# First attention: running sums of two of eight activations moved to GpSimd and VectorE, q scaled on GpSimd

**Trace summary.** The page is one execution under the profiler, slowest core; times in us unless marked ns, Lnnn a source line. Parts: engine busy times, 40 slices in busy tenths (PEclk is TensorE's granted clock), DMA queues, the critical chain, the costliest instruction groups (busy, mean ns, idle before and its releaser), DMA issues. The chain is left out here.

```text
span 2624.3 us, 44181 instructions
## 1 busy us (share of the span) xinstructions
PE 2030.2 (77%) x16596; PEld 1036.9 (40%) x16596; DVE 1809.6 (69%) x2939; ACT 1181.1 (45%) x2401; POOL 424.1 (16%) x576
## 2 busy tenths in 40 slices
PE   4367776973242978999996988898969798788898
PEld 3011111532121952333334322687634345555554
DVE  6588898655685568888864499433556688767665
ACT  3599999231000215777773422233624202146433
POOL 2000000010056132322221152111730000001100
PEclk9688888955576987999996787899979898998899
DMA  7631210000044642333210010222113324100000
GB/s 272 135 49 25 47 25 0 1 15 10 0 150 152 193 109 47 52 53 58 43 15 9 9 37 21 74 90 70 49 38 97 108 95 117 44 7 24 1 0 32
DMA packets 146752, 155.60 MB, mean 59 GB/s; under 512 B 53004, under 2 KB 122314, under 8 KB 146562
## 3 DMA queue, kind: packets, MB, share of 16 engines
q1 hardware_dynamic: 131912, 119.78, 17.6%
q0 software_dynamic: 12928, 25.47, 4.1%
q10 hardware_dynamic: 1728, 7.87, 0.7%
HBM read 87.37 MB, written 68.55 MB: 59 GB/s over the span
## 5 line engine op out<-in xcount | busy, mean ns | idle before, releaser
L381 ACT ACTIVATE a_E<-a_scores,a_nmax 128x512 f32<-128x512 f32 x512 | 343.7, 732 | 18.1 <-DVE a_nmax L340 17.7
L784 DVE TENSOR_REDUCE a_nmax<-a_first 128x2 f32<-128x1024 f32 x256 | 304.4, 1219 | 59.4 <-PE a_first L885 57.0
L866 ACT ACTIVATE a_E<-a_scores 128x512 f32<-128x512 f32 x512 | 287.8, 596 | 98.9 <-PE a_scores L898 96.4
L340 DVE TENSOR_REDUCE a_nmax<-a_scores 128x2 f32<-128x1024 f32 x256 | 300.5, 1218 | 33.1 <-PE a_scores L398 31.1
L398 PE MATMUL a_scores<-a_Vh,a_Kh 48*128 48x512 bf16 x512 | 111.8, 452 | 136.5 <-ACT a_E L381 104.7
L885 PE MATMUL a_first<-a_Kh,a_Qh 48*128 48x512 bf16 x512 | 180.1, 418 | 23.9 <-DVE a_nmax L784 17.2
L898 PE MATMUL a_scores<-a_Qh,a_Kh 51*128 51x512 bf16 x512 | 182.5, 391 | 14.0 <-ACT a_E L866 9.9
L920 PE MATMUL a_out<-a_E,a_V 128*32 128x256 f32 x2048 | 164.3, 394 | 0.0
L409 PE MATMUL a_out<-a_E,a_QS 128*32 128x512 f32 x1024 | 160.3, 704 | 2.6 <-DVE a_QS L350 2.6
L398 PEld LDWEIGHTS a_scores<-a_Vh,a_Kh 48*128 48x128 bf16 x512 | 24.7, 95 | 303.6 <-ACT a_E L381 228.6
L381 ACT ACTIVATION_READ_ACCUMULATOR a_E<-a_scores,a_nmax 128x1 f32 x512 | 128.7, 251 | 0.0
(11 more groups left out here) (466 smaller groups left out, 4452.8 us busy)
## 6 DMA issues: line engine op xcount, KB each, us to landing
f_up<-in_L_up SPq DMA_DIRECT2D x32, 256.0 KB, 3.4
slots<-zeros ACTq DMA_DIRECT2D x12, 640.0 KB, 15.1
a_rows_k<-a_parts SPq DMA_DIRECT2D x16, 384.0 KB, 3.4
a_Kh<-a_rows_k SPq DMA_DIRECT2D x16, 384.0 KB, 5.9
a_Vh<-a_rows_v SPq DMA_DIRECT2D x16, 384.0 KB, 9.8
a_Qh<-a_rows_q SPq DMA_DIRECT2D x32, 192.0 KB, 4.6
a_Kh<-a_rows_k SPq DMA_DIRECT2D x32, 192.0 KB, 5.0
f_xe<-slots SPq DMA_DIRECT2D x40, 128.0 KB, 2.0
```

Source lines behind the costliest of these rows:

```text
L340: v.tensor_reduce(nmax[:, rd % 2, r1, :, q], ps_s[u % 3][:], AX.X, ALU.max, negate=True).then_inc(S["max_ready"], 1)
L381: m = a.activation(E[:, u % NE, x], ps_s[u % 3][:, x], ACT.Exp, bias=nmax[:, rd % 2, r1, x, q:q + 1], accum_out=Z[:, rd % 2, r1, x, q:q + 1])
L784: v.tensor_reduce(out, ps_f[u % 2][:], AX.X, ALU.max, negate=True).then_inc(S["max_ready"], 1)
L866: a.activation(E[:, u % NE, x], ps_s[x][:], ACT.Exp, scale=SCALE).then_inc(S["exp_ready"], 1)
```

**Starting point.**

| | us |
|---|---|
| median of three runs | 2616.94 |
| lowest, highest | 2601.32, 2620.76 |
| profiled execution: its time, its span | 2626.89, 2624.3 |
| first attention (first to last exponential) | 96.3 to 455.9 |
| VectorE, ScalarE, TensorE busy, 276 to 366 us | 80.5, 87.3, 64.0 of 90 |
| granted TensorE clock, 276 to 366 us | 0.88 |

**Task.**

```python
x = L0_attn_x                                   # (8, 512, 128)
xn = _layernorm(x, axis=-1)
q = (x @ Wq + bq).reshape(b, h, dh, t)
k = (x @ Wk + bk).reshape(b, h, dh, t)
v = (x @ Wv + bv).reshape(b, h, dh, t)
attn = jnp.einsum('bhdt,bhds->bhts', k, v) * temperature
attn = jax.nn.softmax(attn, axis=-1)
out = jnp.einsum('bhdt,bhts->bhds', q, attn)
...
x = x + _L0_attn_ref(xn, ...) + _L0_ffn_ref(xn, ...)
```

**Change tried.** For the units with q = 1 the second exponential (x = 1) no longer accumulates its row sum. GpSimd halves those exponentials by three additions, 512 to 256, 128 and 64 elements, and VectorE reduces the 64 into Z with one instruction for both row blocks of the round, before the reciprocal. The multiplication of q by the reciprocals moves from VectorE to GpSimd, behind the fold of the fourth unit of the next round. TensorE's output step of a row block is cut into two steps of 256 columns, one after each unit's scores from unit 9 on instead of two steps of 512 columns a round from unit 8 on. Score buffers rotate across batches, and the batches are written out.

```diff
--- before.py
+++ after.py
@@ -304,7 +304,8 @@
         ps_s = [k.ps(f"a0_scores{i}", [128, 2, T]) for i in range(3)]
         ps_o = [k.ps(f"a0_out{i}", [128, T]) for i in range(2)]
         S = {n: g.sem(f"a0_{n}") for n in (
-            "zeroed", "scores_ready", "max_ready", "exp_ready", "scale_ready", "used", "added")}
+            "zeroed", "scores_ready", "max_ready", "exp_ready", "folded", "rz_ready", "scale_ready", "used", "added")}
+        fold = k.sb("a0_fold", [128, 2, 2, T // 2])
 
         def unit(u):
 
@@ -313,42 +314,39 @@
             r1, q = divmod(n, 2)
             return rd, i, 2 * rr + r1, r1, q
 
-        def batches(eng, body):
-
-            body(0, 0, False)
-            body(1, 1, True)
-            with eng.Fori(1, NB // 2) as i:
-                for s in range(2):
-                    body(i * 2 + s, s, True)
+        def batches(body):
+
+            for b in range(NB):
+                body(b, b % 2, b > 0)
+
+        def bank(b, u):
+            return ps_s[(b * NU + u) % 3]
 
         with nc.Block() as block:
             @block.sync
             def _(sp):
-                with sp.Fori(0, NB // 2 - 1) as i:
-                    for s in range(2):
-                        sp.wait_ge(S["scores_ready"], (i * 2 + s) * NU + NU)
-                        load(sp, i * 2 + s + 2, s)
+                for b in range(2, NB):
+                    sp.wait_ge(S["scores_ready"], (b - 1) * NU)
+                    load(sp, b, b % 2)
 
             @block.vector
             def _(v):
-                v.memset(QS[:], 0.0)
-                v.drain()
+                v.memset(QS[:], 0.0).then_inc(S["zeroed"], 1)
 
                 def row_max(b, u):
                     rd, i, r, r1, q = unit(u)
                     v.wait_ge(S["scores_ready"], b * NU + u + 1)
-                    v.tensor_reduce(nmax[:, rd % 2, r1, :, q], ps_s[u % 3][:], AX.X, ALU.max,
+                    v.tensor_reduce(nmax[:, rd % 2, r1, :, q], bank(b, u)[:], AX.X, ALU.max,
                                     negate=True).then_inc(S["max_ready"], 1)
 
-                def scale_q(b, rd):
-                    i, rr = divmod(rd, 2)
+                def invert(b, rd):
                     v.wait_ge(S["exp_ready"], b * NU + rd * 4 + 4)
-                    v.reciprocal(rZ[:, rd % 2], Z[:, rd % 2])
-                    v.drain()
-                    qs = QS[:, 2 * rr:2 * rr + 2].rearrange("c r (j y) -> c r j y", j=4)[:, :, :, 40 * i:40 * i + HD]
-                    qt = QT[:, b, 2 * rr:2 * rr + 2].rearrange("c r (j y) -> c r j y", j=4)[:, :, :, HD * i:HD * i + HD]
-                    v.tensor_tensor(qs, qt, rZ[:, rd % 2].rearrange("c r x q -> c r (x q)").unsqueeze(3).broadcast_to(
-                        [C, 2, 4, HD]), ALU.mult).then_inc(S["scale_ready"], 1)
+                    v.wait_ge(S["folded"], (b * NRD + rd + 1) * 2)
+                    v.tensor_reduce(Z[:, rd % 2, :, 1, 1], fold[:, rd % 2, :, 0:T // 8], AX.X, ALU.add)
+                    if b or rd >= 2:
+                        v.wait_ge(S["scale_ready"], b * NRD + rd - 1)
+                    v.drain()
+                    v.reciprocal(rZ[:, rd % 2], Z[:, rd % 2]).then_inc(S["rz_ready"], 1)
 
                 def add_out(b, s):
                     v.wait_ge(S["used"], b * NRD + NRD)
@@ -358,16 +356,52 @@
                 def body(b, s, has_prev):
                     for u in range(NU):
                         row_max(b, u)
-                        if u == 2 and has_prev:
-                            scale_q(b - 1, NRD - 1)
-                        if u % 4 == 2 and u > 4:
-                            scale_q(b, u // 4 - 1)
-                        if u == 9 and has_prev:
+                        if u == 3 and has_prev:
+                            invert(b - 1, NRD - 1)
+                        if u % 4 == 3 and u > 4:
+                            invert(b, u // 4 - 1)
+                        if u == 10 and has_prev:
                             add_out(b - 1, 1 - s)
 
-                batches(v, body)
+                batches(body)
+                invert(NB - 1, NRD - 1)
+                add_out(NB - 1, 1)
+
+            @block.gpsimd
+            def _(pool):
+                def fold_row(b, u):
+                    rd, i, r, r1, q = unit(u)
+                    f, e = fold[:, rd % 2, r1], E[:, u % NE, 1]
+                    pool.wait_ge(S["exp_ready"], b * NU + u + 1)
+                    if r1 == 0 and (b or rd >= 2):
+                        pool.wait_ge(S["rz_ready"], b * NRD + rd - 1)
+                    pool.tensor_tensor(f, e[:, 0:T // 2], e[:, T // 2:T], ALU.add)
+                    for n in (T // 4, T // 8):
+                        pool.drain()
+                        m = pool.tensor_tensor(f[:, 0:n], f[:, 0:n], f[:, n:2 * n], ALU.add)
+                    m.then_inc(S["folded"], 1)
+
+                def scale_q(b, rd):
+                    i, rr = divmod(rd, 2)
+                    pool.wait_ge(S["rz_ready"], b * NRD + rd + 1)
+                    qs = QS[:, 2 * rr:2 * rr + 2].rearrange("c r (j y) -> c r j y", j=4)[:, :, :, 40 * i:40 * i + HD]
+                    qt = QT[:, b, 2 * rr:2 * rr + 2].rearrange("c r (j y) -> c r j y", j=4)[:, :, :, HD * i:HD * i + HD]
+                    pool.tensor_tensor(qs, qt, rZ[:, rd % 2].rearrange("c r x q -> c r (x q)").unsqueeze(3).broadcast_to(
+                        [C, 2, 4, HD]), ALU.mult).then_inc(S["scale_ready"], 1)
+
+                def body(b, s, has_prev):
+                    for u in range(NU):
+                        if u % 2 == 1:
+                            fold_row(b, u)
+                        if u % 4 == 3:
+                            if u > 4:
+                                scale_q(b, u // 4 - 1)
+                            elif has_prev:
+                                scale_q(b - 1, NRD - 1)
+
+                pool.wait_ge(S["zeroed"], 1)
+                batches(body)
                 scale_q(NB - 1, NRD - 1)
-                add_out(NB - 1, 1)
 
             @block.scalar
             def _(a):
@@ -378,11 +412,12 @@
                         if u % 4 == 0 and (has_prev or rd >= 4):
                             a.wait_ge(S["used"], b * NRD + rd - 3)
                         for x in range(2):
-                            m = a.activation(E[:, u % NE, x], ps_s[u % 3][:, x], ACT.Exp,
-                                             bias=nmax[:, rd % 2, r1, x, q:q + 1], accum_out=Z[:, rd % 2, r1, x, q:q + 1])
+                            total = None if x and q else Z[:, rd % 2, r1, x, q:q + 1]
+                            m = a.activation(E[:, u % NE, x], bank(b, u)[:, x], ACT.Exp,
+                                             bias=nmax[:, rd % 2, r1, x, q:q + 1], accum_out=total)
                         m.then_inc(S["exp_ready"], 1)
 
-                batches(a, body)
+                batches(body)
 
             @block.tensor
             def _(pe):
@@ -390,44 +425,43 @@
                     rd, i, r, r1, q = unit(u)
                     if u == 0:
                         pe.wait_ge(rows_sem[s], (b - s) * 32 + 64)
-                    if u >= 3:
+                    if b or u >= 3:
                         pe.wait_ge(S["exp_ready"], b * NU + u - 2)
-                    elif u < 2 and has_prev:
-                        pe.wait_ge(S["exp_ready"], b * NU + u - 1)
                     for x in range(2):
-                        m = pe.matmul(ps_s[u % 3][:, x], Kh[64 * x:64 * x + KR, s, i + 4 * q, r * 128:(r + 1) * 128],
+                        m = pe.matmul(bank(b, u)[:, x], Kh[64 * x:64 * x + KR, s, i + 4 * q, r * 128:(r + 1) * 128],
                                       Vh[64 * x:64 * x + KR, s, i + 4 * q, :], start=True, stop=True)
                     m.then_inc(S["scores_ready"], 1)
 
-                def outputs(b, s, rd, r1):
+                def outputs(b, s, rd, part):
                     i, rr = divmod(rd, 2)
+                    r1, half = divmod(part, 2)
                     r = 2 * rr + r1
-                    if r1 == 0:
+                    cols = slice(half * (T // 2), (half + 1) * (T // 2))
+                    if part == 0:
                         pe.wait_ge(S["scale_ready"], b * NRD + rd + 1)
                     for j in range(4):
                         x, q = divmod(j, 2)
-                        m = pe.matmul(ps_o[s][32 * j:32 * j + 32, :], QS[:, r, 128 * j + 32 * i:128 * j + 32 * i + 32],
-                                      E[:, (rd * 4 + r1 * 2 + q) % NE, x],
-                                      start=(i == 0 and r == 0), stop=(i == 3 and r == R - 1))
-                    if r1 == 1:
+                        m = pe.matmul(ps_o[s][32 * j:32 * j + 32, cols],
+                                      QS[:, r, 128 * j + 32 * i:128 * j + 32 * i + 32],
+                                      E[:, (rd * 4 + r1 * 2 + q) % NE, x, cols],
+                                      start=(i == 0 and r == 0 and half == 0), stop=(i == 3 and r == R - 1),
```

(25 more changed lines are left out.)

**After the run.** Slower: a run takes 4.9% more time than it did.

The kernel after takes 2741.9 us in the median (2737.2 to 2772.0, ten runs), the kernel before 2620.1 beside it; the ratio is 1.0488, with an interval of 1.0451 to 1.0526. That is 122 us more, and outside the range that was forecast.

What follows compares the result with a forecast made beforehand. ScalarE paced the first attention at 5.62 us a round; a new chain through GpSimd's scale of q would make it 6.7. From 2605 us, +70 for 64 rounds and 10 for half clock were added; predicted 2697 us, range 2665 to 2728.

Steps and rivals of the forecast that it cites:

- this loop: First attention: unit 10's scores wait in TensorE behind GpSimd's fold and scale of q; exponentials 10 start at 4.2 us; +70 us.
- the time lost at half clock: First attention: phases with TensorE at half its clock double its 0.9 us in the chain; 10 us added.
- the round at full clock: First attention: exponentials 10 start at 4.2 us, units 10 and 11 take 2.5, so 6.7 us instead of 5.62.
- ScalarE saves 12 us of sum reads: First attention: two of eight sum reads dropped, 0.09 us each over 64 rounds, 12 us off ScalarE.
- VectorE comes out even: First attention: VectorE trades a multiply for a short reduction, about even.
- If nothing else moved, 2605 us: Whole kernel: the time with only the saved sum reads in the first attention, without the new chain.
- GpSimd delivers 1.9 us after the exponentials: First attention: three halvings at 1.4 us, with two drains and the multiply of 64 elements estimated at 1.9.
- Exponentials of two units take 2.5 us: First attention: units 10 and 11 take 2.5 us on ScalarE after exponentials 10 start at 4.2 us.
- The strongest way to the other side: First attention: GpSimd delivers within about 0.8 us of the exponentials, the 1.6 us of wait vanish, giving 2605 us.
- cutting the output steps in two costs TensorE time: First attention, rival from the experiments: halved output steps cost TensorE time and clock, busy 244 us against 160; no chance given.
- GpSimd has time to spare: First attention, rival from the experiments: GpSimd has slack, so two more additions leave 2740 us unchanged; no chance given.

**Why the prediction was wrong in size and right in cause.**

**The main cause of the 122 us is a wait in TensorE's in-order stream.** GpSimd scales q only behind its fold of the newest unit. TensorE has the output step that needs this scale in front of the scores of a later unit. So fold, scale, output step, scores, maximum and the exponentials of two units follow one another once a round: a round lasts 7.73 us in the mean where it was 5.62, in 62 rounds 131 us more. With the scale called ahead of the fold and nothing else changed the kernel took 2582.6 us instead of 2741.9; with TensorE's output steps two units later instead, 2585.2 us. The forecast named this loop, said slower by over 1%, and gave 2697 us; the upper end of its range, 2728, lies 14 us below the measured time. The wait was right; two terms of the sum were too small: the time lost at half clock, 10 us where it was 38, and the round at full clock, 6.7 us where it was 7.12. Either of them right would have moved the forecast by 28 or by 26 us, and a range of the same width around it would have reached 2742.

**ScalarE saves 12 us of sum reads, and VectorE comes out even: right, but hidden.** The exponential behind one without its sum starts 0.09 us earlier, and VectorE's short reduction takes 0.28 us where its multiplication took 0.23. In the kernel with the scale moved ahead a round takes 5.17 us in the median. Six exponentials at a pitch of 0.66 and two at 0.57 are 5.10 us of it, and VectorE repeats its four maxima and two small operations every 5.16 us. "If nothing else moved, 2605 us" was 22 us too high. From the first to the last exponential that kernel takes 332 us against 359 before, 27 us less where the saved reads are 12; the rest lies in other stages or in the spread of runs. With the stall gone TensorE also kept a clock of 0.97, where the kernel before had 0.86. How much of this is the clock, the steps of 256 columns or the batches written out was not tried.

**GpSimd delivers 1.9 us after the exponentials: nearly right.** From the start of the fold to the end of the scale it was 1.73 + 0.30 = 2.03 us, and 0.07 us more from the end of the exponentials to the start of the fold. The three halvings took 0.73, 0.46 and 0.32 us against the 0.70, 0.42 and 0.28 drawn as a straight line from additions of other stages. Between 256 and 128 elements that is (726 - 455) / 128 = 2.1 ns an element. The Trainium skill, GPSIMD Engine Reference, section "Elementwise — side-by-side cycle accounting", puts a two-input addition at about 2.6 cycles an element and 4497 ns for 2048 elements, by division 2.2 ns an element. The trace agrees with its 2.1 ns.

**Exponentials of two units take 2.5 us: too short.** The loop needs the end of the fourth exponential, not the point where a fifth could start: three starts 0.66 us apart and a last of 0.69 us are 2.69. That is 0.2 us a round, and another 0.2 lie in the leg before it: from the end of the exponentials that the fold waits for to the start of the next ones that wait for the scale it was 0.07 + 1.73 + 2.62 = 4.42 us instead of 4.2. A round at full clock is 7.12 us, where the forecast had 6.7; 0.42 x 62 = 26 us of the miss.

**Ten microseconds for half clock: far too small, and this is the larger of the two steps that failed.** By the forecast half clock doubles the 0.9 us of TensorE in a round. That was right: a round whose hand-over, the first output step behind the scale, runs at half clock takes 7.99 us, and one at full clock 7.12, 0.87 less. What was wrong is how often. Ten us are such rounds 11 times in 64, and the forecast gives no reason for so few. In the kernel after, 30 of 62 hand-overs fell at half clock and 8 between the levels, and most of the other rounds met the half clock further on. The mean round was 7.73 us, so the cost was 0.61 x 62 = 38 us. Some 2 us of them, by estimate, are VectorE's adds of seven finished batches, at the 0.27 us that one adds to a half-clock round. From 276 to 366 us the granted clock was 0.88 before and is 0.65 after, as the new stall leaves TensorE idle some 2 us of every round. That the clock followed from the stall is shown by the kernel with the scale moved ahead: the same matmuls in the same number of steps, and 0.97. The Trainium skill, TensorE: Matmul & The Clock Gate, section "What's actually happening", has it that the throttled state is the default and activity releases it. The trace agrees, with 0.68 in the loop with the stall and 0.97 without it.

**The sum.** For the loop the forecast had 70 us and 10 for the clock, 80. With 62 rounds it is 1.08 x 62 = 67, 26 for the longer full-clock round and 38 for the clock, 131 us, and the loop grew by 130. The loop began 1.4 us earlier than before, the last output steps add 6 and the next feed-forward 1.5; in the profiled pair the router of the next layer then gave 21 back by its clock, 0.50 before and 0.87 after, with unchanged code. With 1.4 us behind the router that leaves 117 us between the two spans; between the medians it is 122. What set the router's clock was not tried. Had the whole growth of the loop reached the medians, the miss would have been some 8 us larger: that it did not was no part of the forecast.

**The strongest way to the other side was the right one to name, but its figure was wrong.** It said that the wait vanishes when the scale comes within 0.8 us of the exponentials. By the forecast's own terms 0.8 + 0.53 + 0.39 + 1.22 + 0.2 is 3.1 us against the 2.6 of the other exponentials, a round of 5.6 us as before; the wait vanishes only at 0.3. The scale came at 2.1. In the kernel with the scale moved ahead it is done, in the round at 302 us, 0.5 us before the newest exponentials end, and that kernel takes 1.1% less than the kernel before (ratio 0.9892, 0.9835 to 0.9948).

**Rivals that fell.** One was that cutting the output steps in two costs TensorE time: with whole steps the kernel took 2804.3 us, 62 more, since the step stands in the loop and is twice as long. The other was that GpSimd has time to spare: two more additions of 128 elements between fold and scale, 1.15 to 1.2 us a round on an engine that is idle more than half of it, cost 94 us.

**What to carry to other kernels.**

When work moves to a less loaded engine, don't add up its busy time: walk from the event that lets it start to the instruction that waits for it, and look at what stands behind that wait in the waiting engine's in-order stream. Here one swap of two calls, or the consumer two units later, turned a change of +4.9% into one of -1.1%. And where a forecast has a stall on TensorE in it, its clock need not be that of the profile before: price the matmuls on the path at both levels, and let the range reach up to all of them at half clock. Here that is 0.92 us in each of 64 rounds, 59 us instead of 10, and the upper end of the range would have been about 2745 us.

**What the runs showed of the hardware that was not expected.**

TensorE's clock in the loop fell with its waits, though the work in all stayed the same. With 2048 output matmuls of 256 columns it was granted 0.68 with one stall of about 2 us a round, and 0.97 with the same matmuls and no such stall; they were busy 244 and 165 us. The kernel before, with the same columns in 1024 matmuls, had 0.86. The same work also took 489 us in one case and 332 in the other, so whether the length of a stall or the thinner work decides is not told apart here.

Within one round of the kernel after, the clock changes level. These are windows of one microsecond from 222.35 us on, the start of a scale of q (busy us and counts of TensorE's matmuls, its weight loads, VectorE, ScalarE and GpSimd, then the granted clock, the share of DMA and GB/s).

```profile
222.35:223.35 1.00, 0.65 (x10) 0.24 (x10) 0.00 (x0) 0.99 (x3) 0.30 (x2) 1.00 0.00 0
223.35:224.35 1.00, 1.00 (x10) 0.17 (x10) 0.64 (x1) 0.00 (x0) 0.79 (x2) 0.78 0.00 0
224.35:225.35 1.00, 1.00 (x14) 0.30 (x10) 0.92 (x2) 0.38 (x1) 0.72 (x2) 0.50 0.00 0
225.35:226.35 1.00, 1.00 (x10) 0.11 (x2) 1.00 (x2) 1.00 (x5) 0.00 (x0) 0.50 0.00 0
226.35:227.35 1.00, 1.00 (x10) 0.20 (x8) 0.93 (x3) 1.00 (x4) 0.00 (x0) 0.51 0.00 0
227.35:228.35 1.00, 0.47 (x6) 0.10 (x2) 0.94 (x2) 0.83 (x2) 0.61 (x1) 1.00 0.00 0
```

TensorE is idle until 222.70 us. The clock drops to half about 1.2 us later, while TensorE is at work again, and is full once more from 227.35 us, half a microsecond before the next idle stretch begins. So in this round the hand-over ran at full clock and the steps behind it at half; in the round at 306.77 us the hand-over ran at half, and that round was 0.87 us longer.
